# A graph layer on eight cores: supports one group ahead, scaling late, the own block inside the stream, gathers from row 6144, and 56 rows to a partition

## The chip, the cores and the metric

The kernel runs as one program on all 8 cores of a Trainium2 chip (cores 0 to 3 are one die, 4 to 7 the other). Nothing is exchanged between the cores: each has its own 1024 rows of the result. The time is that of the device for one execution, taken by the slowest core, in microseconds (us), and the figure compared is the median over runs.

## The reference

```python
x, adj: (8192, 128), (8192, 8192) float32    # adj: diagonal, and elsewhere nonzero with chance 0.000244
a_hat = adjacency + jnp.eye(8192)
dinv = jnp.sum(a_hat, axis=1) ** (-0.5)
a_norm = dinv[:, None] * a_hat * dinv[None, :]
support = x @ W.T + b
x = _layernorm(x + a_norm @ support, axis=-1)
```

So an output row needs the row sum (degree) of its own row, and, for every nonzero of its row, x and the degree of the row that the nonzero points to. A degree is a sum over all 8192 columns of a row.

## The kernel before, in words

A core owns 1024 rows (8 tiles of 128). Its input `own_t` holds the transposed strip: 7168 rows (all that it does not own, and one of zeros) of 1024 numbers, 4 KB each. A row of `own_t` that is all zeros is never needed. Of the others the core needs the whole row of the adjacency (for its degree) and x; both lie in four arrays `rest0` to `rest3`, 2080 numbers of a row in each.

**Stage one, the stream.** SyncE (SP) loads `own_t` in 28 batches of 1 MB (B = 2 rows for each of 128 partitions) into a ring of four, `c_ring`; a slot is refilled when ScalarE (ACT) has taken the absolute sums of its rows (L381, `found`), VectorE (DVE) has added its first 768 columns into `own_sum` (L462, `own_added`), and TensorE (PE) has counted the last 256 columns (L638, `c_counted`). In `own_t[b*256:(b+1)*256]` partition p has rows 2p and 2p+1 of the batch, so a batch is one contiguous MB. After each window of four batches (1024 rows) the nonzero rows are numbered: DVE `mark`, PE `rank_rows`, DVE `number` (one-hot tiles `group_hot` and `slot_hot`), PE `index_rows` (L633), DVE `list_rows` (L454, L456), which writes row numbers into `row_at` and raises `at_ready`. On each engine these calls stand at fixed steps of the next window's batches: `rank_rows` at step 0, `number` and `index_rows` at step 1, `list_rows` at step 2. `BOUND` says how many groups of 128 rows are closed after each window. After the 28 batches SP issues the own diagonal block (`own_block`, 4 MB in four DMAs, L273), which DVE and PE add and count too; then come the own degrees (`own_deg`), the supports of the own rows, and `own_base`.

**Stage two, the groups.** 13 groups of up to 128 listed rows. For each, GpSimd (POOL) issues five indirect DMAs: a row of `own_t` into `t_ring` (four slots, L318), and four parts into `a_ring` (three groups by four parts, L329); rows past the end of the list are skipped. `gather(g)` first waits until window `max(window_of(g), FIRST_GATHER)` is listed, with FIRST_GATHER = 4 (row 5120). It waits then for `multiplied` of group g-4 (the t slot) and, for each part, for the sums of group g-3 and for its transposition. DVE and ACT each sum a share of every part (L517, L391, `sum_part`). PE turns x and multiplies it by W (`make_support`, L693, L697), DVE adds the bias (`add_bias`, L524), POOL takes degree to the power -0.5 (`root`, L336), DVE scales (`scale`, L532), PE multiplies (L685, 16 matmuls, and 16 more for the own block in the first eight groups). POOL runs `root(g-3)` only behind the five issues of `gather(g)`. On DVE the order for a group is parts 0 to 2, bias, part 3, then `scale` at once, which waits for POOL's root; on PE it is `multiply(g)`, then `make_support(g+1)`.

**Stage three.** The layernorm over `ps_out` and four stores. `extra_groups` is a branch taken only if more than 13 groups are needed.

Of the kernel before, what the change touches and what calls it, by code (L numbers as in the profile page):

```python
# [40 lines left out]
FIRST_GATHER = 4  # L41
# [17 lines left out]
def build_program():  # L59
# [9 lines left out]
    with ExitStack() as ctx:  # L69
# [170 lines left out]

        def closed(w):
            return BOUND[w] if w < len(BOUND) else ALL_GROUPS
# [43 lines left out]
        def _(pool):  # L286
# [13 lines left out]
            nc.gpsimd.iota(row_no[:], pattern=[[B * P, BATCHES], [1, B]], base=-REST, channel_multiplier=B,  # L300
# [7 lines left out]
            for k in range(GRING * H):  # L308
                nc.gpsimd.memset(a_ring[:, k], 0.0).then_inc(ring_zeroed, 1)  # L309
# [104 lines left out]
        def _(dve):  # L414
# [43 lines left out]
            def add(b, tiles):  # L458

                if b >= 1:  # L460
                    dve.wait_ge(own_added, b)
                nc.vector.tensor_tensor(own_sum[:], own_sum[:], tiles[:, :, 0:VC], ALU.add).then_inc(own_added, 1)  # L462

            dve.wait_ge(const_set, 12)
            for b in range(BATCHES):
                dve.wait_ge(*c_landed(b))
                add(b, c_ring[:, b % CRING])
                w, step = b // WB - 1, b % WB
                if w >= 0:
# [4 lines left out]
                    if step == 2:  # L474
                        list_rows(w)
            mark(W - 1)
            for b in range(OWN_BATCHES):
                dve.wait_ge(own_in[b], 16)
                add(BATCHES + b, own_block[:, b * B:(b + 1) * B])
                if b == 0:  # L480
                    number(W - 1)
                if b == 1:
                    list_rows(W - 1)
            dve.wait_ge(first_ready, W)
            nc.vector.tensor_copy(extra_count[:], first_rank[:, W:W + 1]).then_inc(count_ready, 1)
# [3 lines left out]
            dve.wait_ge(const_in, 32)  # L489
            for n in range(2):  # L490
                dve.wait_ge(own_sup_done, n + 1)
                half = slice(n * OT // 2, (n + 1) * OT // 2)
                nc.vector.tensor_tensor(own_support[:, half], ps_own_sup[n][:].rearrange("p (k f) -> p k f", f=F),
                                        bias[:].unsqueeze(1).to_broadcast([P, OT // 2, F]), ALU.add)\
                  .then_inc(own_sup_ready, 1)
            dve.wait_ge(own_summed, 1)
            nc.vector.tensor_scalar(own_deg[:], ps_own_deg, 1.0, None, ALU.add).then_inc(own_deg_ready, 1)

# [27 lines left out]
            def scale(g):  # L526
# [35 lines left out]
            for g in range(GROUPS):  # L562
                sum_part(g, 0)
                sum_part(g, 1)
                sum_part(g, 2)
                if g == 0:
                    sum_part(g, 3)
                    own_base()
                    add_bias(g)
                else:  # L570
                    add_bias(g)
                    sum_part(g, 3)
                scale(g)
                if g == EXTRA_AT:
                    extra_groups(dve, extra_group)

# [34 lines left out]
        def _(pe):  # L611
# [32 lines left out]
            for b in range(BATCHES):  # L644
# [109 lines left out]
```

## Time and profile before

| | |
|---|---|
| median of 3 runs | 327.58 us (327.05 to 328.32) |
| the profiled execution | 327.95 us |
| its longest span, core 2 | 326.4 us |
| spans of the eight cores | 320.3 to 326.4 us |
| TensorE busy | 168.8 us (52%) |
| VectorE busy | 156.0 us (48%) |
| ScalarE busy | 127.1 us (39%) |
| GpSimd busy | 111.0 us (34%) |
| moved by the DMA engines, core 2 | 92.77 MB, mean 284 GB/s |

The profile has one page for the slowest core and answers for all cores. The busy share of an engine is over the whole span, which has stages of very different kind. The DMA line of the page gives the mean busy share of the core's 16 DMA engines in 40 equal slices, and GB/s what they moved. The granted clock of TensorE is 1.0 (of 2.4 GHz) through the stream and between 0.5 and 0.8 in the second stage.

### The profile page before, as it was taken

To read this page: it belongs to the slowest core of one execution; us is meant where nothing else is said; L and a number is where in the kernel's file an instruction comes from. 1 tells how busy PE (TensorE), PEld (TensorE's weight loads), DVE (VectorE), ACT (ScalarE), POOL (GpSimd) and SP (SyncE) were. 2 spreads that over 40 slices of the span, in tenths; PEclk is the share of its full clock that TensorE was granted. 3 is DMA by queue.
4 is the path that set the end of the run, shared out by engine and by line. 5 is a ranking of instruction groups with operands and counts; after the bars stand their busy time and mean duration, and the time that the engine had idled before them with its cause. 6 is when DMAs were issued, how large, how long until landed. Compare 5 with 4: busy or idle time off the path is not lost.

```text
span 326.4 us, 3232 instructions; the slowest of 8 cores (320.3 to 326.4 us)
## 1 busy us (share of the span) xinstructions
PE 168.8 (52%) x864; PEld 158.7 (49%) x864; DVE 156.0 (48%) x235; ACT 127.1 (39%) x238; POOL 111.0 (34%) x113
## 2 busy tenths in 40 slices
PE   0640697597967815226454725618347252545570
PEld 0640697597966815226443624617447152544440
DVE  0661786768669414223763452424510541546642
ACT  0860856665765400002705145052350325315532
POOL 8991000000008872000465254352452236240012
PEclk9999999999999999999858778586575659556596
DMA  7989749998999999999999999999999999993002
GB/s 184 306 271 302 284 182 292 293 300 295 318 308 286 311 331 330 333 347 311 320 313 333 353 308 333 335 336 325 327 347 324 339 328 333 337 326 104 0 0 64
DMA packets 16919, 92.77 MB, mean 284 GB/s; under 512 B 2196, under 2 KB 4500, under 8 KB 7188
## 3 DMA queue, kind: packets, MB, share of 16 engines
q0 software_dynamic: 9360, 57.77, 53.7%
q1 hardware_dynamic: 7536, 34.74, 34.0%
q8 instruction: 9, 0.15, 0.2%
q14 instruction: 14, 0.11, 0.1%
HBM read 96.40 MB, written 0.52 MB: 297 GB/s over the span
## 4 chain that ended last, share of the span: by engine, by line
PE 32%; DMA 30%; issue 16%; POOL 8%; DVE 6%; ACT 3%; SPq 1%; POOLq 1%; DVEq 1%; ACTq 0%
PE ps_out L685 19%; DMA c_ring<-own_t 16%; DMA own_block<-own_cols 14%; POOL a_ring L329 6%; PE ps_out L638 5%; PE ps_idx L633 4%; POOL dinv L336 2%; DVE parts L517 2%; PE ps_out L712 1%; DVE support L532 1%; ACT a_ring L391 1%; DVE group_hot L447 1%; ACT junk L381 1%; PE ps_turn L667 1%; PE ps_turn L693 1%
## 5 line engine op out<-in xcount | busy, mean ns | idle before, releaser
L685 PE MATMUL ps_out<-support,t_ring 128*128 128x128 f32 x208 | 45.0, 404 | 60.5 <-DVE support L532 60.5
L381 ACT ACTIVATE junk<-c_ring 128x1024 bf16<-128x1024 f32 x56 | 58.7, 1048 | 44.0 <-DMA c_ring<-own_t 44.0
L685 PEld LDWEIGHTS ps_out<-support,t_ring 128*128 128x128 f32 x208 | 42.1, 309 | 63.8 <-issue 63.8
L329 POOL DMA_INDIRECT a_ring<-rest,row_at x52 | 59.8, 1149 | 28.8 <-PE ps_turn L693 15.4
L462 DVE TENSOR_TENSOR own_sum<-own_sum,c_ring 128x1536 f32<-128x1536 f32 x28 | 49.2, 1757 | 28.5 <-DMA c_ring<-own_t 27.7
L517 DVE TENSOR_REDUCE parts<-a_ring 128x1 f32<-128x960 f32 (+1 forms) x52 | 56.4, 1128 | 6.2 <-issue 6.2
L638 PE MATMUL ps_out<-one,c_ring 128*128 128x1 f32 x224 | 50.2, 351 | 17.6 <-DMA c_ring<-own_t 17.6
L638 PEld LDWEIGHTS ps_out<-one,c_ring 128*128 128x128 f32 x224 | 49.5, 331 | 18.1 <-issue 18.1
L391 ACT ACTIVATE a_ring<-a_ring 128x1120 f32<-128x1120 f32 (+1 forms) x52 | 57.7, 1114 | 0.0
L318 POOL DMA_INDIRECT t_ring<-own_t,row_at x13 | 14.3, 1099 | 118.9 <-DVE row_at L456 72.3
L398 ACT COPY x_t<-ps_turn 128x128 f32<-128x128 f32 x13 | 3.5, 266 | 98.4 <-PE ps_turn L693 98.4
L633 PE MATMUL ps_idx<-group_hot,own_support 128*128 128x56 f32 x112 | 25.4, 421 | 19.5 <-DVE group_hot L447 19.5
L633 PEld LDWEIGHTS ps_idx<-group_hot,own_support 128*128 128x128 f32 x112 | 24.4, 330 | 19.9 <-issue 19.9
L524 DVE TENSOR_TENSOR support<-ps_sup,bias 128x128 f32<-128x128 f32 x13 | 3.8, 291 | 43.8 <-PE ps_sup L697 43.8
L309 POOL MEMSET a_ring<- 128x2080 f32 x12 | 21.4, 1923 | 0.0
L532 DVE TENSOR_SCALAR support<-support,dinv 128x128 f32<-128x128 f32 x13 | 3.7, 286 | 36.7 <-POOL dinv L336 36.7
L685 PE MATMUL ps_out<-own_support,own_block 128*128 128x128 f32 x128 | 19.9, 322 | 0.0
L685 PEld LDWEIGHTS ps_out<-own_support,own_block 128*128 128x128 f32 x128 | 19.8, 244 | 0.0
L462 DVE TENSOR_TENSOR own_sum<-own_sum,own_block 128x1536 f32<-128x1536 f32 x4 | 7.0, 1758 | 25.1 <-DMA own_block<-own_cols 25.1
L638 PE MATMUL ps_out<-one,own_block 128*128 128x1 f32 x32 | 7.4, 351 | 20.7 <-DMA own_block<-own_cols 20.7
L638 PEld LDWEIGHTS ps_out<-one,own_block 128*128 128x128 f32 x32 | 7.1, 328 | 21.0 <-issue 21.0
L386 ACT COPY junk<-ps_turn 128x512 f32<-128x512 f32 x2 | 1.2, 586 | 38.3 <-PE ps_turn L667 38.3
(76 smaller groups left out, 139.0 us busy)
## 6 DMA issues: line engine op xcount, KB each, us to landing
c_ring<-own_t SPq DMA_DIRECT2D x28, 1024.0 KB, 9.9
own_block<-own_cols SPq DMA_DIRECT2D x4, 1024.0 KB, 34.3
a_ring<-rest,row_at POOLq DMA_INDIRECT x52, 18.7
base<-x_own SPq DMA_DIRECT2D x1, 512.0 KB, 14.7
out<-base SPq DMA_DIRECT2D x4, 128.0 KB, 1.8
t_ring<-own_t,row_at POOLq DMA_INDIRECT x13, 15.5
w_t_sb<-w_t SPq DMA_DIRECT2D x1, 64.0 KB, 9.4
bias<-b SPq DMA_DIRECT2D x1, 64.0 KB, 10.4
```

The source lines that it names most:

```text
L309: nc.gpsimd.memset(a_ring[:, k], 0.0).then_inc(ring_zeroed, 1)
L318: nc.gpsimd.indirect_dma_start(out=t_rows(g), out_offset=None, in_=own_t, in_offset=bass.IndirectOffsetOnAxis(ap=row_at[:, g:g + 1], axis= ...
L329: nc.gpsimd.indirect_dma_start(out=a_part(g, h), out_offset=None, in_=rest[h], in_offset=bass.IndirectOffsetOnAxis(ap=row_at[:, g:g + 1], ...
L336: nc.gpsimd.tensor_tensor(dinv[:, g:g + 1], deg[:, g:g + 1], neg_half[:, 0:1], ALU.pow)\
L381: nc.scalar.activation(junk[:, k % 2], c_tile(k), ACT.Abs, accum_out=col_abs[:, k:k + 1])\
L391: nc.scalar.activation(share, share, ACT.Copy, accum_out=parts[:, g, H + h:H + h + 1])\
L462: nc.vector.tensor_tensor(own_sum[:], own_sum[:], tiles[:, :, 0:VC], ALU.add).then_inc(own_added, 1)
L517: nc.vector.tensor_reduce(parts[:, g, h:h + 1], a_part(g, h)[:, START[h]:START[h] + V_COLS[h]], AX_X, ALU.add)\
L532: nc.vector.tensor_scalar(support[:, g % 2], support[:, g % 2], dinv[:, g:g + 1], None, ALU.mult)\
L633: done = nc.tensor.matmul(ps_idx, slot_hot[:, t], group_hot[:, t], start=t == 0, stop=t == WT - 1)
L638: done = nc.tensor.matmul(ps_own_deg[:, r:r + 1], tile[:, r * P:(r + 1) * P], one[:], start=False, stop=last and r == tiles[-1])
L685: done = nc.tensor.matmul(own_rows(r), columns[:, r * P:(r + 1) * P], s, start=False, stop=last and r % 2 == 1)
```

## The change

Five things:

- **Order of rows.** Partition p streams rows 56p to 56p+55 of `own_t`, two in each batch, instead of two rows out of each contiguous MB. The size of a DMA and the 8 KB that each partition takes are the same; the partitions' pieces of a batch now lie 56 rows (224 KB) apart. `row_no` follows.
- **Own block inside the stream.** The four own DMAs are issued behind batches 8, 12, 16 and 20, and added and counted behind batches 11, 15, 19 and 23. The own degrees come before the last window's listing.
- **Later steps and gathers.** `index_rows` goes from step 1 to 2, `list_rows` from 2 to 3; FIRST_GATHER from 4 to 5, so that the first gather waits for the listing at batch 27, the last.
- **Supports one group ahead.** PE makes the support of g+1 before it multiplies group g.
- **Scaling late.** DVE sums part 3 and the degree of g-1, then parts 0 and 1 of group g, and only then scales g-1.

DVE also zeroes four of the twelve `a_ring` parts that POOL zeroed, and the own supports and `own_base` come behind parts 0 and 1 of group 0.

```diff
-FIRST_GATHER = 4
+FIRST_GATHER = 5
+OWN_LOAD = (8, 12, 16, 20)
+OWN_ADD = (11, 15, 19, 23)
+DVE_ZEROES = 4
...
+        def added(b):
+
+            return b + 1 + sum(at < b for at in OWN_ADD)
...
-                    sp.wait_ge(own_added, b - CRING + 1)
+                    sp.wait_ge(own_added, added(b - CRING))
...
-                             own_t[b * B * P:(b + 1) * B * P].rearrange("(p k) i -> p k i", k=B))\
+                             own_t[0:REST].rearrange("(p b k) i -> p b k i", p=P, k=B)[:, b])\
...
-            for b in range(OWN_BATCHES):
-                sp.dma_start(own_block[:, b * B:(b + 1) * B],
-                             own_cols[b * B * P:(b + 1) * B * P].rearrange("(k p) i -> p k i", p=P))\
-                  .then_inc(own_in[b], 16)
+                if b in OWN_LOAD:
+                    n = OWN_LOAD.index(b)
+                    sp.dma_start(own_block[:, n * B:(n + 1) * B],
+                                 own_cols[n * B * P:(n + 1) * B * P].rearrange("(k p) i -> p k i", p=P))\
+                      .then_inc(own_in[n], 16)
...
-            for k in range(GRING * H):
+            for k in range(DVE_ZEROES, GRING * H):
                 nc.gpsimd.memset(a_ring[:, k], 0.0).then_inc(ring_zeroed, 1)
...
                     if step == 1:
                         number(w)
-                    if step == 2:
+                    if step == 3:
                         list_rows(w)
+                if b in OWN_ADD:
+                    n = OWN_ADD.index(b)
+                    dve.wait_ge(own_in[n], 16)
+                    add(added(b), own_block[:, n * B:(n + 1) * B])
             mark(W - 1)
...
+            def add_parts(g):
                 dve.wait_ge(v_summed, (g + 1) * H)
                 dve.wait_ge(a_summed, (g + 1) * H)
                 nc.vector.tensor_reduce(deg[:, g:g + 1], parts[:, g], AX_X, ALU.add).then_inc(deg_ready, 1)
+
+            def scale(g):
                 dve.wait_ge(dinv_ready, g + 1)
...
             for g in range(GROUPS):
                 sum_part(g, 0)
                 sum_part(g, 1)
+                if g == 0:
+                    own_supports()
+                    own_base()
+                else:
+                    scale(g - 1)
                 sum_part(g, 2)
-                if g == 0:
-                    sum_part(g, 3)
-                    own_base()
-                    add_bias(g)
-                else:
-                    add_bias(g)
-                    sum_part(g, 3)
-                scale(g)
-                if g == EXTRA_AT:
+                add_bias(g)
+                if g == EXTRA_AT + 1:
                     extra_groups(dve, extra_group)
+                sum_part(g, 3)
+                add_parts(g)
+            scale(GROUPS - 1)
...
                     if step == 0:
                         rank_rows(w)
-                    if step == 1:
+                    if step == 2:
                         index_rows(w)
...
             rank_rows(W - 1)
-            for b in range(OWN_BATCHES):
-                pe.wait_ge(own_in[b], 16)
-                for k in range(B):
-                    count_columns(own_block[:, b * B + k], range(DVE_TILES, OT))
-                if b == 0:
-                    index_rows(W - 1)
+            pe.wait_ge(own_joined, B - 1)
+            count_columns(own_sum[:, 0], range(DVE_TILES), last=True).then_inc(own_summed, 1)
+            index_rows(W - 1)
...
             for g in range(GROUPS - 1):
+                make_support(g + 1)
                 pe.wait_ge(s_ready, g + 1)
                 pe.wait_ge(*t_landed(g))
                 multiply(t_rows(g), support[:, g % 2], range(OT)).then_inc(multiplied, 1)
...
-                make_support(g + 1)
```

## Rows read from the trace of the kernel before

**Rows 1.** The page of core 2: its span, and DMA busy and GB/s in 40 slices.
```profile
span 326.4 us, 3232 instructions; the slowest of 8 cores (320.3 to 326.4 us)
...
DMA  7989749998999999999999999999999999993002
GB/s 184 306 271 302 284 182 292 293 300 295 318 308 286 311 331 330 333 347 311 320 313 333 353 308 333 335 336 325 327 347 324 339 328 333 337 326 104 0 0 64
```

**Rows 2.** The view of all cores: span and mean granted clock.
```profile
core 2: 326.4 us, clock 0.835
core 3: 323.2 us, clock 0.828
```

**Rows 3.** The DMA queues of core 3: packets, MB, share of 16 engines.
```profile
q0 software_dynamic: 9360, 61.27, 56.7%
q1 hardware_dynamic: 7536, 34.74, 34.0%
```

**Rows 4.** Stretches of core 3: engines' busy us, clock, DMA share, GB/s last.
```profile
0.00:33.00 33.00, 10.52 (x55) 10.15 (x55) 12.62 (x8) 13.00 (x22) 25.05 (x30) 1.00 0.90 277
33.00:48.00 15.00, 11.71 (x64) 11.56 (x63) 11.98 (x21) 10.87 (x21) 0.00 (x0) 1.00 0.61 228
48.00:100.00 52.00, 40.77 (x217) 40.52 (x218) 38.53 (x55) 32.19 (x60) 3.15 (x2) 1.00 0.99 302
...
165.00:296.00 131.00, 64.72 (x329) 59.71 (x328) 50.74 (x73) 46.91 (x90) 52.35 (x57) 0.67 1.00 331
296.00:304.00 8.00, 4.08 (x18) 3.44 (x17) 4.26 (x7) 4.69 (x9) 0.54 (x1) 0.50 0.82 333
```

**Rows 5.** The same view of core 2, one stretch.
```profile
296.00:304.00 8.00, 4.73 (x19) 4.09 (x19) 4.26 (x7) 4.33 (x10) 0.55 (x1) 0.56 0.10 30
```

**Rows 6.** Timeline of core 2, PE's index matmuls of a window: start, length, idle before.
```profile
93.02 3.63 PE L633 MATMUL ps_idx<-group_hot,own_support 128*128 128x56 f32 x16 [3.00 <-DVE group_hot L447]
```

**Rows 7.** Timeline of core 2 where the gathers begin.
```profile
97.08 0.17 DVE L456 CAST row_at<-row_sum 128x2 uint32<-128x2 f32 x1
...
98.20 1.89 POOL L318 DMA_INDIRECT t_ring<-own_t,row_at  x1 [72.27 <-DVE row_at L456]
...
100.39 1.35 POOL L329 DMA_INDIRECT a_ring<-rest,row_at  x1 [0.30 <-issue]
...
101.23 1.76 DVE L462 TENSOR_TENSOR own_sum<-own_sum,c_ring 128x1536 f32<-128x1536 f32 x1 [0.21 <-DMA c_ring<-own_t]
```

**Rows 8.** Timeline of core 2, a whole cycle of a group.
```profile
206.66 3.75 PE L685 MATMUL ps_out<-support,t_ring 128*128 128x128 f32 x16 [5.96 <-DVE support L532]
...
211.21 1.04 POOL L318 DMA_INDIRECT t_ring<-own_t,row_at  x1 [5.35 <-PE ps_out L685]
...
213.71 1.00 POOL L329 DMA_INDIRECT a_ring<-rest,row_at  x1 [1.47 <-PE ps_turn L693]
...
218.65 0.57 POOL L336 TENSOR_TENSOR dinv<-deg,neg_half 128x1 f32<-128x1 f32 x1
219.40 0.28 DVE L532 TENSOR_SCALAR support<-support,dinv 128x128 f32<-128x128 f32 x1 [3.46 <-POOL dinv L336]
...
219.94 3.75 PE L685 MATMUL ps_out<-support,t_ring 128*128 128x128 f32 x16 [5.86 <-DVE support L532]
```

**Rows 9.** Gathers of core 2 issued in 175 to 190: time to landing.
```profile
DMA to landing us min/median/max: 10.2/14.8/17.2
```

**Rows 10.** The same for those issued in 217 to 230.
```profile
DMA to landing us min/median/max: 17.5/20.1/22.2
```

**Rows 11.** The last gathers of core 3: count, length, starts, then time to landing.
```profile
L329 POOL DMA_INDIRECT a_ring<-rest,row_at x2: 990/992/993, 283.2 to 284.4; - x2
...
DMA to landing us min/median/max: 20.7/21.2/21.7
```

**Rows 12.** Timeline of core 3, last group, part 3 and its multiplication.
```profile
309.11 1.13 ACT L391 ACTIVATE a_ring<-a_ring 128x1120 f32<-128x1120 f32 x1
...
311.99 2.02 PE L685 MATMUL ps_out<-support,t_ring 128*128 128x128 f32 x16 [0.57 <-DVE support L532]
```

**Rows 13.** Timeline of core 2 at the start of the groups.
```profile
158.63 1.67 POOL L362 TENSOR_TENSOR own_dinv<-own_deg,neg_half 128x8 f32<-128x8 f32 x1 [34.21 <-DVE own_deg L497]
...
165.27 1.23 DVE L513 TENSOR_TENSOR base<-base,own_support 128x1024 f32<-128x1024 f32 x1 [0.17 <-DVE base L509]
```

More of the change, by code:

```diff
@@ L299, in _ @@
             nc.gpsimd.iota(group_no[:], pattern=[[1, ALL_GROUPS]], base=0, channel_multiplier=0).then_inc(const_set, 1)
-            nc.gpsimd.iota(row_no[:], pattern=[[B * P, BATCHES], [1, B]], base=-REST, channel_multiplier=B,
+            nc.gpsimd.iota(row_no[:], pattern=[[1, TILES]], base=-REST, channel_multiplier=TILES,
                            allow_small_or_imprecise_dtypes=True).then_inc(const_set, 1)
@@ L456, in list_rows, with add @@
                 nc.vector.tensor_copy(row_at[:, new], row_sum[:, new]).then_inc(at_ready, 1)
-            def add(b, tiles):
-                if b >= 1:
-                    dve.wait_ge(own_added, b)
+            def add(n, tiles):
+                if n >= 1:
+                    dve.wait_ge(own_added, n)
                 nc.vector.tensor_tensor(own_sum[:], own_sum[:], tiles[:, :, 0:VC], ALU.add).then_inc(own_added, 1)
+            for k in range(DVE_ZEROES):
+                nc.vector.memset(a_ring[:, k], 0.0).then_inc(ring_zeroed, 1)
             dve.wait_ge(const_set, 12)
@@ L466, in _ @@
                 dve.wait_ge(*c_landed(b))
-                add(b, c_ring[:, b % CRING])
+                add(added(b) - 1, c_ring[:, b % CRING])
                 w, step = b // WB - 1, b % WB
@@ L488, in _, with own_supports @@
                 nc.vector.tensor_tensor(own_sum[:, 0], own_sum[:, 0], own_sum[:, k], ALU.add).then_inc(own_joined, 1)
[L489 to L495, printed above, removed]
+            number(W - 1)
             dve.wait_ge(own_summed, 1)
             nc.vector.tensor_scalar(own_deg[:], ps_own_deg, 1.0, None, ALU.add).then_inc(own_deg_ready, 1)
+            dve.wait_ge(first_ready, W)
+            nc.vector.tensor_copy(extra_count[:], first_rank[:, W:W + 1]).then_inc(count_ready, 1)
+            list_rows(W - 1)
+            def own_supports():
+                dve.wait_ge(const_in, 32)
+                for n in range(2):
+                    dve.wait_ge(own_sup_done, n + 1)
+                    half = slice(n * OT // 2, (n + 1) * OT // 2)
+                    nc.vector.tensor_tensor(own_support[:, half], ps_own_sup[n][:].rearrange("p (k f) -> p k f", f=F),
+                                            bias[:].unsqueeze(1).to_broadcast([P, OT // 2, F]), ALU.add)\
+                      .then_inc(own_sup_ready, 1)
             def own_base():
@@ L652, in _ @@
                         rank_rows(w)
-                    if step == 1:
+                    if step == 2:
                         index_rows(w)
-            rank_rows(W - 1)
-            for b in range(OWN_BATCHES):
-                pe.wait_ge(own_in[b], 16)
-                for k in range(B):
-                    count_columns(own_block[:, b * B + k], range(DVE_TILES, OT))
-                if b == 0:
-                    index_rows(W - 1)
+                if b in OWN_ADD:
+                    n = OWN_ADD.index(b)
+                    pe.wait_ge(own_in[n], 16)
+                    for k in range(B):
+                        count_columns(own_block[:, n * B + k], range(DVE_TILES, OT))
+            rank_rows(W - 1)
+            pe.wait_ge(own_joined, B - 1)
+            count_columns(own_sum[:, 0], range(DVE_TILES), last=True).then_inc(own_summed, 1)
+            index_rows(W - 1)
             pe.wait_ge(base_in, 16)
@@ L679, in _ @@
                 done.then_inc(own_sup_done, 1)
-            pe.wait_ge(own_joined, B - 1)
-            count_columns(own_sum[:, 0], range(DVE_TILES), last=True).then_inc(own_summed, 1)
             def multiply(columns, s, tiles, last=False):
```

10 lines of the change are left out of this document (2 added, 8 removed).

## The prediction

> **What bounds the kernel now.** I read the page first. Its DMA line [rows 1] stands at 8 or 9 tenths almost without a break from the sixth slice to the 36th, while no engine is busy for more than about half of the span; the reader should see a kernel bound by transfers, with two weak places, slices five and six (284 and 182 GB/s), and a tail of four slices in which next to nothing moves. The view of all cores comes next [rows 2]: core 2 ends last at 326.4 us, core 3 3.2 us earlier. The DMA queues [rows 3] and the stretches [rows 4] then say how core 3 spends its time. It has gathered 61.27 MB and moved 34.74 MB on SP's queue, of which 0.52 MB (4 x 128 KB) are the stores at the end; with 0.26 MB of instructions it loads 95.75 MB. Summing rate times length over the stretches, this is reached at 304 us: the DMA engines were saturated up to there (331 GB/s at share 1.00, then 333). The chain of waits begins after it. Core 2 has done moving before 296 us [rows 5], and its 326.4 is set by something else, its consumers, about 30 us behind.
>
> So there are two kinds of core. On core 2 the tail is long because three groups stand summed or unsummed in the ring when the last gather lands. On core 3, among those with the most rows, transfers last 8 us longer and the tail is short: its last parts are issued up to 284.4 us and land 20.7 us or more later, at about 305.2 [rows 11]; the core ends 18.0 us after that.
>
> Are the consumers or the DMA slower in between? A full group is 128 rows of 37,376 bytes (8320 numbers in four parts, 1024 in t), 4.78 MB, 14.5 us at 331 GB/s [rows 4]. The consumers' cycle is 219.94 - 206.66 = 13.3 us [rows 8], a closed loop: multiplication, t gather, part gathers, root, scaling, multiplication. It never waits for a landed part. It began late (the own block landed last), with the ring full, and gains 1.2 us on the DMA in each group; the time from issue to landing grows from 14.8 to 20.1 us [rows 9, 10], as it must when slots come free sooner than the DMA fills them. Thirteen groups are too few to catch up. That lag is what core 2 pays in its tail.
>
> **The change part by part, on core 3.** The sum is one of transfers: stream, gap, gathers, tail.
>
> *Stream.* Without stores 34.22 MB go on SP's queue, with instructions 34.48 MB. Up to 33 us nothing changes: 33 x 277 GB/s = 9.14 MB [rows 4]. 25.34 MB remain, now with no gather beside them. At what rate? The lower bound is 302 GB/s, what the stream does now between 48 and 100 us; the upper is 331, what the same engines do in the gathers [rows 4]. The weak stretch 33:48 (228 GB/s, DMA share 0.61) should go: there PE stood 3.0 us in each window for `group_hot`, then ran 3.63 us of index matmuls ahead of the next count [rows 6], so a slot came free late. With `index_rows` a step later that wait is covered by a count, and the own DMAs need no slot, so they fill holes. But between 48 and 100 us the share is already 0.99, so little is to be gained there. I take 310, nearer to the row of the stream itself: 25.34 / 0.310 = 81.7 us, and the stream ends at 114.7. With 302 it is 116.9, with 331 109.6. The own adds (4 x 1.76 us on DVE, rows 7) lie inside: a window of 5.24 MB lasts 16.9 us at 310, DVE works about 13 of them (five adds of 1.76, and about 4 for numbering).
>
> *Gap.* All of the stream has now landed when the first gather may go, so what stands between is paid on an idle DMA: the add of batch 27 (1.76 us), the listing (0.5), from the written `row_at` at 97.25 to POOL's start at 98.20 (0.95), the issue of the t rows (1.89), [rows 7], and about 1.4 for the last bytes to be acknowledged and the first to move (estimate, from the 1.2 us between 304 and 305.2 of core 3). Sum 6.5. Below, it is 5, if the issue overlaps its own transfer; above, 8, if POOL's part issues (1.35 to 2 us while DVE adds) leave holes. The row that it replaces had no gap: the stream was still loading.
>
> *Gathers.* 61.27 MB at 331 GB/s are 185.1 us, if the ring never runs dry. It holds three groups, 43 us. The 15 first issues take POOL about 23 us (1.0 to 1.9 each with 0.3 between); then `own_dinv` 1.67, and DVE, which stands in `own_base` meanwhile, needs about 4 us more [rows 13]. The third part of `gather(3)` goes about 34 us after the first issue, 9 us before the ring would be dry, and its first two parts go before. `scale` late puts nothing on the path: POOL's loop becomes multiplication 3.75, to t 0.8, five issues 6.4, root 0.6, scaling and starts 1.1, about 12.6 us against 13.3, since part 0 no longer waits 1.47 us for the transposition [rows 8]; it is under 14.5, so each group is multiplied soon after parts 0 and 1 of the next have landed. The slots freed so leave two groups in flight, 28 us of work. Extra waits in this order (PE behind `make_support`, DVE's scale behind two parts) are hidden by that, and cost 2 us a group if the DMA were ever the faster side. The stream of 185.1 us therefore ends at 114.7 + 6.5 + 185.1 = 306.3. Bounds for the rate: 325 and 335, that is +3.4 and -2.3 us.
>
> *Tail.* Landing adds 1.2 (307.5). Then part 3 of the last group is summed at once, and from that ACT instruction to the end core 3 needs 323.2 - 309.11 = 14.1 us [rows 2, 12]; nothing in this is changed. End 321.6 us, against 323.2 before. Core 2, with 57.77 MB, would end its transfers 10.6 us earlier and has about 6 us more behind them, since its last group is nearly empty; it ends near 317, no longer last. DVE's four memsets and the later steps cost nothing: DVE idles until the first batch, and batch 5 is late anyway.
>
> The profiled execution's time is 1.55 us above its longest span, and the median 0.37 below that execution: 321.6 + 1.55 - 0.37 = 322.8 us.
>
> **The rivals.**
> *The stream speeds up fully* (331 GB/s and a gap of 5 us): 5.1 + 1.5 us less, 316.2. For it speaks that the gathers reach this rate on the same engines; against it the share of 0.99 at 302.
> *The stream is slower because of where its rows lie.* The 128 pieces of a batch lie 224 KB apart, not side by side; and the 128 rows of a group are spread over the whole array instead of about 580 rows. No row shows such a pattern in the stream; the gathers, whose pieces of 8 KB lie apart, reach 331, which speaks against it. Place: 25.34 MB of stream. Price: at 270 GB/s 93.9 us instead of 81.7, so 335.0. It decides from 327.6 on, that is 4.8 us later: 25.34 / 86.5 = 293 GB/s.
> The Trainium skill (DMA: Bandwidth & Descriptors, Latency and other measured facts) lists copies whose rate falls with a large power of two as row pitch, 207 GB/s at 512 KiB where a padded 4 MiB pitch gave 214. 224 KB is no power of two and smaller; by that ratio the stream would take 2.8 us longer, 325.6.
> *The later start of the gathers costs what it seems to.* The first now goes 20 us later. If the consumers and not the DMA set the pace (a cycle above 14.5, say 15.2, because POOL's issues take 1.35 each), the lag of 12 x 0.7 = 8 us falls into the tail: 331. Against it: POOL's issues are at 1.00 in the whole second stage [rows 8].
> *Only the tail of core 2 goes,* and core 3 keeps its 323.2, since what the weak stretch gives back the gap takes: 323.2 + 1.2 = 324.4. This is the forecast with the lower stream rate (302: 325.0).
>
> **How the numbers follow.** Forecast, with stream rates 302 to 320: 0.55 (own range 319 to 326). Full stream rate: 0.17, 316. Slower by place of rows: 0.13, 327 to 335. Consumers' pace: 0.07, 331. The change does something else, for the better or worse: 0.08. The range 315.5 to 331 leaves out the worst of the pitch case and half of the last. A measurement of this kernel tells about 0.5% from no change, that is 325.9 and 329.2. Faster: nine tenths of the first, all of the second, a few of the others: 0.71. Same: 0.14, from the upper end of the first and the lower end of the pitch case. Slower: 0.15.
>
> **What would show it.** In the profile after, the weak slices five and six should fill; the DMA should drop to nothing for one slice at most near 115 us, and stand full from there until about 306 on the cores with the most rows; DVE should now wait for landed `a_ring` parts, which it never did; the last core should be one with many rows (1 or 3), not core 2; and from the last landing to the end should be about 14 us. It is wrong if the stream ends well off 115 us, if the gap is not 5 to 8 us, if the gathers' rate moves from 331, or if PE or POOL and not landings end the waits in the groups.

## The result, and the profile after

The changed kernel takes 333.15 us (median of 4 runs, 332.48 to 333.78) where the kernel before took 327.49 beside it: 1.0168 of it, 95% interval 1.0135 to 1.0201. It is slower by 5.7 us. Forecast were 322.8 us and a range up to 331.0. In the profiled execution all eight cores lie between 324.8 and 330.9 us; the slowest there is core 3, one with many rows, and it is core 3 that the prediction added up.

The page of core 3, the changed kernel: span, the DMA's busy tenths and GB/s in 40 slices of 8.3 us.

```profile
span 330.9 us, 3232 instructions; the slowest of 8 cores (324.8 to 330.9 us)
...
DMA  7999999999999339999999999999999999999602
GB/s 216 309 306 313 303 331 319 311 320 340 315 341 298 123 95 304 308 306 338 310 317 317 312 319 330 318 322 345 298 340 313 326 318 327 324 314 338 279 6 63
```

Two things stand out against [rows 1]. The weak slices five and six are full. And there is a hole in slices 14 and 15, behind which the slices read 298 to 345, mostly below 330.

The stretches of core 3, changed kernel (columns as in [rows 4]; DMA share and GB/s are the last two):

```profile
33.00:48.00 15.00, 10.87 (x58) 10.68 (x58) 10.24 (x15) 8.73 (x16) 0.00 (x0) 1.00 0.96 306
48.00:100.00 52.00, 41.35 (x214) 40.82 (x214) 40.47 (x56) 30.14 (x55) 0.00 (x0) 1.00 1.00 328
110.00:111.00 1.00, 1.00 (x6) 1.00 (x6) 0.90 (x6) 1.00 (x3) 0.00 (x0) 1.00 0.61 221
112.00:118.00 6.00, 5.49 (x27) 5.43 (x26) 5.33 (x9) 1.83 (x4) 0.00 (x0) 1.00 0.00 0
120.00:121.00 1.00, 1.00 (x7) 1.00 (x6) 1.00 (x2) 0.00 (x0) 1.00 (x1) 1.00 0.69 102
130.00:313.00 183.00, 73.21 (x359) 66.70 (x358) 68.26 (x93) 62.60 (x113) 65.20 (x70) 0.71 0.98 320
```

The stream, 228 and 302 GB/s before [rows 4], now runs at 306 and 328. Its last byte moves at about 110.6 us, the first of a gather at about 120.3: a gap of 9.7 us. Then 61.27 MB take until about 313, 318 GB/s on the mean.

The chain of waits through the gap, timeline of core 3 (start, length, idle before it and its releaser):

```profile
104.23 1.06 ACT L390 ACTIVATE junk<-c_ring 128x1024 bf16<-128x1024 f32 x1 [0.70 <-DMA c_ring<-own_t]
...
104.59 1.76 DVE L471 TENSOR_TENSOR own_sum<-own_sum,own_block 128x1536 f32<-128x1536 f32 x1
...
111.64 1.06 ACT L390 ACTIVATE junk<-c_ring 128x1024 bf16<-128x1024 f32 x1 [0.32 <-DMA c_ring<-own_t]
...
112.34 0.62 DVE L456 TENSOR_TENSOR group_hot<-group_hot,marked_no 128x448 f32<-128x448 f32 x1
...
112.88 3.62 DVE L471 TENSOR_TENSOR own_sum<-own_sum,c_ring 128x1536 f32<-128x1536 f32 x2
...
113.22 3.63 PE L648 MATMUL ps_idx<-group_hot,own_support 128*128 128x56 f32 x16 [0.51 <-DVE group_hot L456]
...
116.96 0.21 DVE L463 TENSOR_TENSOR row_sum<-row_sum,ps_idx 128x56 f32<-128x56 f32 x1 [0.47 <-PE ps_idx L648]
117.28 0.15 DVE L465 CAST row_at<-row_sum 128x1 uint32<-128x1 f32 x1
...
118.38 1.20 POOL L327 DMA_INDIRECT t_ring<-own_t,row_at  x1 [99.84 <-DVE row_at L465]
```

The last batch has landed by 111.64 us, but DVE is two batches behind: the numbering of the window ends at 112.96, and only then come the adds of batches 26 and 27. When batch 24 has landed (104.23) DVE still has the last own add of 1.76 us ahead of it, and the numbering follows; from there to the listing DVE waits for no batch. PE's index matmuls wait for that numbering too (113.22 to 116.85), and the listing waits for them. The forecast had one add between the last landing and the listing.

Who waited for whom, core 3:

```profile
ACT a_ring L400 <- DMA a_ring<-rest,row_at: 115.4, 48, 5.1
DVE parts L529 <- DMA a_ring<-rest,row_at: 101.9, 46, 4.8
```

No such line stood in the kernel before, whose cycle waited for no landed part [rows 8]. The consumers have caught up, and the DMA alone sets the pace. Issue to landing of a part is now 39.7 us in the median where it was 19.3 on this core, so parts are issued long before the DMA gets to them.

The end of core 3:

```profile
313.74 3.62 PE L700 MATMUL ps_out<-support,t_ring 128*128 128x128 f32 x16
...
315.94 1.14 ACT L400 ACTIVATE a_ring<-a_ring 128x1120 f32<-128x1120 f32 x1 [0.97 <-DMA a_ring<-rest,row_at]
...
317.15 2.78 PE L745 MATMUL ps_turn<-own_block,ident 128*128 128x512 f32 x6
...
317.58 0.54 POOL L345 TENSOR_TENSOR dinv<-deg,neg_half 128x1 f32<-128x1 f32 x1 [8.88 <-DVE deg L541]
318.30 0.29 DVE L546 TENSOR_SCALAR support<-support,dinv 128x128 f32<-128x128 f32 x1 [0.86 <-POOL dinv L345]
...
319.77 1.95 PE L700 MATMUL ps_out<-support,t_ring 128*128 128x128 f32 x16
```

From the last ScalarE sum to the end are 330.9 - 315.94 = 15.0 us on core 3, and 16.6 to 17.9 us on the seven others; in the kernel before it is 14.1 or 14.2 on all eight. Between the scaling (over at 318.6) and the last multiplication (319.77) PE is still in six warming matmuls (they write `ps_turn`, and nothing reads the result), which had to wait for group 11.

**The sum, term by term, core 3:**

| term | forecast | measured | difference |
|---|---|---|---|
| stream's data ended | 114.7 | 110.6 | -4.1 |
| gap | 6.5 | 9.7 | +3.2 |
| gathers, 61.27 MB | 185.1 (331 GB/s) | 192.8 (318) | +7.7 |
| to the last sum | 1.2 | 2.8 | +1.6 |
| tail | 14.1 | 15.0 | +0.9 |
| end of the span | 321.6 | 330.9 | +9.3 |

### The profile page after: what moved, and what is told of

Read it like the earlier page. It is cut to its first block, busy times and chain, and to the rows that moved or that the text cites. A ratio compares the mean times of both kernels' runs of the same rounds, so it can differ in the third digit from the quotient of the medians.

```text
span 330.9 us, 3232 instructions; the slowest of 8 cores (324.8 to 330.9 us)
## 1 busy us (share of the span) xinstructions
PE 171.3 (52%) x864; PEld 161.6 (49%) x864; DVE 162.9 (49%) x239; ACT 131.4 (40%) x238; POOL 95.7 (29%) x109
## 3 DMA queue, kind: packets, MB, share of 16 engines
q0 software_dynamic: 9360, 61.27, 57.1%
## 4 chain that ended last, share of the span: by engine, by line
DMA 65%; issue 12%; PE 8%; DVE 7%; ACT 3%; POOL 1%; SPq 1%; POOLq 0%; DVEq 0%; another core or an unknown queue 0%; ACTq 0%
DMA a_ring<-rest,row_at 44%; DMA c_ring<-own_t 21%; PE ps_idx L648 3%; PE ps_out L700 2%; ACT a_ring L400 2%; DVE own_sum L471 2%; DVE a_ring L474 2%; ACT junk L390 1%; PE ps_out L653 1%; POOL a_ring L338 1%; PE ps_turn L745 1%; DVE group_hot L456 1%; DVE group_hot L448 1%; PE ps_sup L712 0%; DVE own_support L507 0%
## 5 line engine op out<-in xcount | busy, mean ns | idle before, releaser
L529 DVE TENSOR_REDUCE parts<-a_ring 128x1 f32<-128x960 f32 (+1 forms) x52 | 59.1, 1137 | 113.4 <-DMA a_ring<-rest,row_at 101.9
L338 POOL DMA_INDIRECT a_ring<-rest,row_at x52 | 52.5, 1009 | 16.1 <-issue 15.5
L712 PE MATMUL ps_sup<-w_t_sb,x_t 128*128 128x128 f32 x26 | 10.0, 487 | 49.0 <-ACT x_t L407 48.5
L708 PE MATMUL ps_turn<-ident,a_ring 128*128 128x128 f32 x13 | 5.2, 400 | 56.0 <-DMA a_ring<-rest,row_at 44.4
L712 PEld LDWEIGHTS ps_sup<-w_t_sb,x_t 128*128 128x128 f32 x26 | 6.5, 311 | 52.3 <-issue 52.3
L708 PEld LDWEIGHTS ps_turn<-ident,a_ring 128*128 128x128 f32 x13 | 2.3, 173 | 58.3 <-issue 58.2
L345 POOL TENSOR_TENSOR dinv<-deg,neg_half 128x1 f32<-128x1 f32 x13 | 7.4, 571 | 33.3 <-DVE deg L541 33.1
L318 POOL MEMSET a_ring<- 128x2080 f32 x8 | 14.3, 1914 | 0.0
L390 ACT ACTIVATION_READ_ACCUMULATOR junk<-c_ring 128x1 f32 x56 | 10.4, 186 | 0.0
L400 ACT ACTIVATION_READ_ACCUMULATOR a_ring<-a_ring 128x1 f32 x52 | 9.7, 186 | 0.0
## 6 DMA issues: line engine op xcount, KB each, us to landing
a_ring<-rest,row_at POOLq DMA_INDIRECT x52, 39.7
```

Source lines behind the costliest of these rows:

```text
L338: nc.gpsimd.indirect_dma_start(out=a_part(g, h), out_offset=None, in_=rest[h], in_offset=bass.IndirectOffsetOnAxis(ap=row_at[:, g:g + 1], ...
L390: nc.scalar.activation(junk[:, k % 2], c_tile(k), ACT.Abs, accum_out=col_abs[:, k:k + 1])\
L400: nc.scalar.activation(share, share, ACT.Copy, accum_out=parts[:, g, H + h:H + h + 1])\
L529: nc.vector.tensor_reduce(parts[:, g, h:h + 1], a_part(g, h)[:, START[h]:START[h] + V_COLS[h]], AX_X, ALU.add)\
L708: nc.tensor.transpose(ps_turn[:, 0:P], a_part(g, 0)[:, 0:F], ident[:]).then_inc(x_turned, 1)
L712: nc.tensor.matmul(ps_sup[:, 0:F], x_t[:], w_t[:], start=True, stop=True).then_inc(sup_done, 1)
```

## The experiments

The ratio is to the kernel before, run on the same chip in the same group of runs, with its 95% interval. GB/s are those of core 3 in 48 to 100 us (stream) and 165 to 280 us (gathers). In that last stretch the kernel before has 331 and the changed kernel 322. These two traces come from another group of runs than those below, where dense gathers read 335 to 339 and the changed kernel 327; whether the chip makes that offset is not shown, so rates are best compared among the runs below.

**The order of rows undone.** In the changed kernel:
```diff
-                             own_t[0:REST].rearrange("(p b k) i -> p b k i", p=P, k=B)[:, b])\
+                             own_t[b * B * P:(b + 1) * B * P].rearrange("(p k) i -> p k i", k=B))\
...
-            nc.gpsimd.iota(row_no[:], pattern=[[1, TILES]], base=-REST, channel_multiplier=TILES,
+            nc.gpsimd.iota(row_no[:], pattern=[[B * P, BATCHES], [1, B]], base=-REST, channel_multiplier=B,
```


> The changed kernel with the old order of rows alone (a batch is one contiguous MB again, and a group's 128 rows lie close together). Changed kernel: 333.15 us; its gathers moved about 320 GB/s on core 3 where the kernel before had 331. Theory 1, the rate of the gathers fell because the rows of a group are now spread over the whole array: the gathers return to about 331 GB/s, 6 to 7 us less, so 326 to 327.5; the stream stays at 325 to 332. Theory 2, the rate fell because of how the gathers are issued (20 ahead with nothing beside them, all cores in step): no change, 332 to 334. Theory 3, the new order sped the stream up (302 to 327 GB/s): the stream falls back to about 305, its end comes 6 us later, 336 to 339.

Measured: 323.8 us, 0.991 (0.9881 to 0.994). Stream 331 GB/s, gathers 337. Theory 1 holds; the stream does not need the new order (theory 3 falls), nor does the issue pattern slow the gathers (theory 2 falls). The kernel went from slower than before to faster by this edit alone, and lies below the 326 to 327.5 us expected, since the gathers reach more than 331.

**The order of rows alone,** in the kernel before (the reverse edit).


> The kernel before with the new order of rows alone. Theory 1 (spread rows gather slower): gather stretches of core 3 fall from 331 to about 321, heavy cores end their transfers 6 us later; core 2 is bound by its consumers and stays; 329 to 332. Theory 2 (issue pattern): 327 to 328, unchanged. Theory 3 (the order speeds the stream): the stretch 48 to 100 rises from 302 to about 325 GB/s and the time falls by 3 to 4 us.

Measured: 328.87 us, 1.0067 (1.0034 to 1.0099). Gathers 324 GB/s on core 3 where before has 331. The sign is theory 1's, the size at its low end; that the consumers hide a part there is likely, but not shown. Theory 3 had foretold a faster stream. Core 3 does read 318 GB/s instead of 302, but 205 instead of 228 in 33 to 48 us, and over the eight cores 48 to 98 us read 300 to 323 where before has 299 to 314.

**The gathers one window earlier.**
```diff
-FIRST_GATHER = 5
+FIRST_GATHER = 4
```


> The changed kernel with the gathers let go one window earlier (row 5120). In the changed kernel the DMA stands nearly idle from 110 to 121 us on core 3, since the first gather waits for the listing behind the last batch. If that hole is a loss in full, this version fills it with four batches still in the stream and gains 10 to 11 us: 322 to 324. Rival: the bytes then share the engines and the stream slows, the own degrees come later, and the gathers stop with a full ring, so most is given back: 329 to 333.

Measured: 319.3 us, 0.9778 (0.9723 to 0.9833), against 1.0168 and 1.0113 of the changed kernel: 11 to 13 us. The hole is gone; core 3:

```profile
110.00:120.00 10.00, 8.98 (x51) 8.84 (x50) 8.80 (x16) 2.19 (x4) 8.38 (x7) 1.00 0.99 294
```

It was a loss in full, and here even more than the 9.7 us of its width on core 3.

**The second stage of before in the changed kernel.**
```diff
-                else:
-                    scale(g - 1)
...
-            scale(GROUPS - 1)
+                scale(g)
...
-                make_support(g + 1)
                 pe.wait_ge(s_ready, g + 1)
...
+                make_support(g + 1)
```
(The branch for extra groups goes back with it.)


> The changed kernel with the order of the second stage of before (support behind the multiplication, scaling at once behind the parts). The claim is that the DMA sets the pace of the second stage on the heavy cores and either order is hidden: 332.5 to 334, with a tail from the last landing that is 0 to 3 us longer. Rival: with the closed cycle of 13.3 us and extra waits for landed parts inside it the old order falls behind, slots come free later and the time grows by over 5 us: above 338.

Measured: 330.61 us, 1.0134 (1.0077 to 1.0191). Not slower, and by the medians a little faster than the changed kernel; unclear by itself, taken up below. From the last ScalarE sum to the end are 14.1 to 15.6 us over the eight cores, where the changed kernel has 15.0 to 17.9.

**The changed kernel again,** beside the next two.


> The changed kernel once more, beside the others of this group, so that each is compared on one chip. Every theory: 1.017 of the kernel before, 332 to 334 if that takes 327.5.

Measured: 332.39 us, 1.0113 (1.0056 to 1.017). Gathers 327 GB/s on core 3. So two measurements of the same kernel put it at 1.011 and 1.017.

**Pitch or spread.** The new order does two things: it moves a batch's pieces 224 KB apart in the stream, and a group's rows far apart in the gathers. A second copy of the strip, laid out on its own, parts them.
```diff
+    own_s = nc.dram_tensor("own_s", [REST, OWN], F32, kind="ExternalInput").ap()
...
+                             own_s[0:REST].rearrange("(p b k) i -> p b k i", p=P, k=B)[:, b])\
...
+        own_s = np.ascontiguousarray(rest_t.reshape(BATCHES, P, B, OWN).transpose(1, 0, 2, 3)).reshape(REST, OWN)
```
with the old `row_no`: the stream at the pitch, the gathers dense.


> The changed kernel, with the stream reading a copy of the strip that is laid out so that the 128 pieces of a batch still lie 224 KB apart but hold the rows of the old order; the listed rows, and so the gathers, are those of the old order (a group's 128 rows close together). Theory A, the price is in the gathers of spread rows: as with the old order of rows altogether, 0.99 of before, 323 to 325, gathers at 337 GB/s. Theory B, the price comes through the stream's pitch: as the changed kernel, 331 to 334.

Measured: 325.33 us, 0.992 (0.9887 to 0.9953). Stream 334, gathers 339 GB/s:

```profile
48.00:100.00 52.00, 41.04 (x214) 40.57 (x214) 40.46 (x56) 29.96 (x55) 0.00 (x0) 1.00 0.99 334
165.00:280.00 115.00, 50.48 (x267) 47.49 (x267) 41.18 (x57) 40.54 (x73) 44.76 (x48) 0.69 0.99 339
```

The pitch costs the stream nothing.

The counterpart reads contiguous MBs of a copy in the new order, with the new `row_no`.


> The counterpart: the stream reads contiguous MBs out of a copy laid out for it, but lists the rows of the new order, so the gathers fetch rows spread over the whole array. Theory A: gathers at about 321 GB/s as in the changed kernel, 331 to 334. Theory B: 323 to 326.

Measured: 331.86 us, 1.0124 (1.0072 to 1.0175). Stream 335, gathers 326 GB/s. The price is in the gathers.

**Both gains together:** old order of rows and FIRST_GATHER = 4.


> The changed kernel with the old order of rows and the gathers from row 5120. If the order of rows (9 us) and the hole ahead of the first gather (11 to 13 us) are separate losses, both gains add up: 319.3 minus 61 MB x (1/322 - 1/337 us per KB) = 8.5 us, so 311 to 313, 0.955 of before. If they are one loss seen twice (the later start only mattered because the gathers were slow), 317 to 319.

Measured: 314.85 us, 0.9603 (0.9564 to 0.9641). Most of both adds up (0.9778 times 0.991 / 1.014 would be 0.956); a little is lost.

**Is it distance?** Contiguous stream of a copy in random order, with the row numbers from a table.
```diff
+                if b == 0:
+                    sp.dma_start(row_no[:], no_in).then_inc(table_in, 16)
...
+        table = np.random.default_rng(c).permutation(np.arange(-REST, 0))
+        own_s = np.ascontiguousarray(rest_t[table])
```


> As the kernel whose stream is contiguous and whose gathers are spread (1.012 of before, gathers at 326 GB/s), but the streamed copy holds the rows in a random order, and their numbers come from a table. The rows of a group are then spread over the array as widely, at random distances instead of multiples of 56 rows. If the distance as such costs (rows far apart), the gathers stay at 322 to 327 GB/s and the time at 1.01 to 1.02 of before. If the regular step of 56 rows (224 KB in the strip, 455 KB in the other arrays) is what costs, they return to 335 or more and the time to 0.99.

Measured: 322.98 us, 0.9857 (0.9805 to 0.9909). Gathers 337 GB/s: as fast as dense. Distance as such costs nothing, and the first explanation ("spread over the whole array") was too coarse. The same stretch, 165 to 280 us of core 3, first with the step of 56 rows and contiguous stream, then with random rows:

```profile
165.00:280.00 115.00, 48.41 (x249) 45.24 (x248) 39.46 (x54) 38.88 (x70) 44.76 (x48) 0.68 0.99 326
```

```profile
165.00:280.00 115.00, 47.62 (x255) 44.42 (x254) 40.93 (x57) 40.11 (x72) 44.96 (x49) 0.72 1.00 337
```

The engines' work and the DMA share are alike; only the last column differs.

**Another regular step.** The same with a table in which neighbours lie 57 rows apart, and one with 32.
```diff
+        table = np.resize(np.arange(-REST, 0), 57 * REST)[::57].reshape(BATCHES, B, P).transpose(0, 2, 1).reshape(-1)
```
```diff
+        table = np.arange(-REST, 0).reshape(224, 32).T.reshape(BATCHES, B, P).transpose(0, 2, 1).reshape(-1)
```


> As the version with random rows (0.986 of before, gathers at 337 GB/s): contiguous stream, row numbers from a table, gathers from row 6144. Here neighbours in a group lie a multiple of 57 rows apart instead of 56 (0.5 MB in the four arrays, 228 KB in the strip). If any regular step slows the gathers: 1.01 of before and 322 to 327 GB/s. If the size of the step does (56 rows are a multiple of 32 KB in the strip, 57 are not): 0.985 to 0.99, 335 or more.

> The same with a step of 32 rows, 128 KB in the strip and 260 KB in the other arrays, both with more factors of two than 56 rows have. If factors of two in the step are the cost, this is slower than with 56: 1.02 or more of before, gathers under 320 GB/s. If it is something else about 56, 0.985 to 1.01.

Measured: 322.49 us, 0.9899 (0.9871 to 0.9926), gathers 336 GB/s with 57; 322.49 us, 0.9893 (0.9866 to 0.992), 337 GB/s with 32. First 57, then 32:

```profile
165.00:280.00 115.00, 50.30 (x259) 46.80 (x258) 40.76 (x56) 40.11 (x72) 44.74 (x48) 0.67 1.00 336
165.00:280.00 115.00, 48.08 (x261) 44.89 (x260) 42.01 (x58) 41.33 (x74) 44.74 (x48) 0.70 1.00 337
```

These two regular steps are harmless, and so are the many factors of two of 32. Both explanations fall. What is left is that the mapping with 56 rows, on which each partition has a block of rows of its own, costs 6 to 9 us (the ratio is higher by 0.018 to 0.027 in the pairs above) and three others do not. All eight cores agree: in 165 to 280 us every trace with 56 rows reads 319 to 329 GB/s on each core, and those of the changed kernel and its variants with any other mapping 333 to 340. A table with the step of 56 was not run, so that it is the step and not the way in which the numbers are made is likely, but not shown: the contiguous stream with 56 differs from these three by its table, and numbers made without a table in the dense order gave 337 to 339.

**What filled the stream?** First the steps alone, in the kernel before:
```diff
-                    if step == 2:
+                    if step == 3:
                         list_rows(w)
...
-                    if step == 1:
+                    if step == 2:
                         index_rows(w)
```


> The kernel before with index_rows at step 2 and list_rows at step 3, alone. In the changed kernel the stream runs at 306 to 326 GB/s in 33 to 48 us (228 before) and 328 to 335 in 48 to 100 us (302 before). If PE's wait for group_hot in front of the counts held the stream, as the prediction says, this alone brings both stretches most of the way (over 315), but the gathers start one batch later: 322 to 326. If the gain came from the own DMAs that need no ring slot, the stream stays near 302 to 308 and the time at 327 to 328.

Measured: 317.35 us, 0.97 (0.9654 to 0.9747). Two moved calls of the change are worth 3%, more than the expectation. Core 3:

```profile
33.00:48.00 15.00, 12.43 (x67) 12.41 (x67) 13.24 (x23) 11.27 (x23) 0.00 (x0) 1.00 0.86 283
48.00:100.00 52.00, 45.82 (x246) 45.43 (x247) 42.95 (x62) 35.67 (x65) 8.70 (x7) 1.00 1.00 337
```

The kernel before has 228 and 302 there [rows 4]. Between 59 and 98 us PE's index matmuls now start with no wait:

```profile
84.49 3.64 PE L633 MATMUL ps_idx<-group_hot,own_support 128*128 128x56 f32 x16
```

where in the kernel before there were 3.0 us of idle PE ahead of it [rows 6].

Then the own block inside the stream, with the steps of before (old rows, FIRST_GATHER = 4, old second stage):


> The version with the old order of rows, gathers from row 5120 and the second stage of before, whose index_rows and list_rows are put back to steps 1 and 2: what is left of the change is the own block inside the stream. If the own DMAs fill the stream's holes, the stretch 48 to 100 us is at 325 GB/s or more and the time near 316 to 318. If PE's wait is what held the stream, it is at 300 to 310, and the time at 319 to 322.

Measured: 316.31 us, 0.966 (0.9613 to 0.9707). Stream 299 GB/s in 33 to 48 us and 329 in 48 to 100 us, although PE still waits 2.4 to 3.1 us before each index. Either part alone brings the stream most of the way; both together read 323 and 334 and take 0.9537 (the next run). Why either is enough is argued, not shown: the ring has four slots, and both a slot that comes free sooner and a transfer that needs none leave more to do for the DMA.

**The order of the groups,** old rows and FIRST_GATHER = 4 throughout. First with the second stage of before:


> The best version so far (old order of rows, gathers from row 5120, 314.85 us, 0.960 of before) with the second stage of before: support behind the multiplication, scaling at once. Claim: with the DMA saturated, the order of the groups is worth only what it takes off the tail: 314 to 318, that is 0 to 1% slower. Rival: the old closed cycle of 13.3 us with waits for landed parts inside it lags and the tail of the kernel before comes back: 320 or more.

Measured: 311.33 us, 0.9537 (0.9494 to 0.958). Against the expectation this is faster than with the new one (0.9603), so the pair was run again on one chip, with a third from which the warming matmuls are taken:
```diff
-WARM = 3
+WARM = 0
```


> Old order of rows, gathers from row 5120, new order of the groups, once more (0.960 before), beside its counterpart on one chip. In its trace core 5 ends last although its last part was summed no later: PE is still in the multiplication of group 11 (late, since scaling waits for parts 0 and 1 of group 12) when the last root is taken, then runs the six warming matmuls (2.9 us) and only then the last multiplication. If the new order costs through this tail, this is 1 to 3 us slower than the counterpart; if the earlier difference was chance, the two agree within 1 us.

> The counterpart with the old order of the groups (0.954 before): 0.952 to 0.956 of before, with 14.0 to 14.1 us from the last ScalarE sum to the end on every core, since the warming matmuls run while the last parts are still summed.

> As the first of this group, without the six warming matmuls. If they stand in the way of the last multiplication, the tail falls to about 14 us and the time to that of the counterpart (0.954), with the last 16 matmuls perhaps 1 to 2 us longer at the lower granted clock, which the layernorm partly hides. If the tail is long for another reason, nothing changes: 0.960.

Measured: new order 314.16 us, 0.9598 (0.9566 to 0.963); old order 312.25, 0.9529 (0.9491 to 0.9566); new order without warming matmuls 311.36, 0.95 (0.9468 to 0.9531). From the last ScalarE sum to the end of the span are 15.3 to 16.9 us over the eight cores in the first, 14.0 to 15.2 in the second, 14.0 to 15.4 in the third. The end of core 5, in the first run of the new order:

```profile
295.43 3.62 PE L700 MATMUL ps_out<-support,t_ring 128*128 128x128 f32 x16
295.80 1.14 ACT L400 ACTIVATE a_ring<-a_ring 128x1120 f32<-128x1120 f32 x1
...
297.64 0.54 POOL L345 TENSOR_TENSOR dinv<-deg,neg_half 128x1 f32<-128x1 f32 x1 [5.99 <-DVE deg L541]
298.37 0.29 DVE L546 TENSOR_SCALAR support<-support,dinv 128x128 f32<-128x128 f32 x1 [0.86 <-POOL dinv L345]
298.85 2.88 PE L745 MATMUL ps_turn<-own_block,ident 128*128 128x512 f32 x6
301.56 0.61 PE L700 MATMUL ps_out<-support,t_ring 128*128 128x128 f32 x4
```

and of the same core with the old order:

```profile
290.34 3.41 PE L698 MATMUL ps_out<-support,t_ring 128*128 128x128 f32 x16 [5.75 <-DVE support L546]
...
294.82 2.75 PE L740 MATMUL ps_turn<-own_block,ident 128*128 128x512 f32 x6
...
297.70 0.28 DVE L546 TENSOR_SCALAR support<-support,dinv 128x128 f32<-128x128 f32 x1 [0.86 <-POOL dinv L345]
298.14 2.02 PE L698 MATMUL ps_out<-support,t_ring 128*128 128x128 f32 x16 [0.57 <-DVE support L546]
```

Scaling group 11 late makes its multiplication late. It ends when the last root is already under way, and the warming matmuls, meant to run in PE's idle time, run after it and in front of the last multiplication. There the last scaled support waits 2.9 us. Without them the new order has the old one's tail. The new order costs 2 to 3 us, taking the warming matmuls out gives as much back, and then no gain of it is seen either. The old order without them was not run.

**The gathers from row 4096,** old rows, old second stage, FIRST_GATHER = 3.


> The best version (old rows, old order of groups) with the gathers let go one window earlier still, from row 4096. In 100 to 120 us its stream and gathers moved only 300 to 315 GB/s; if more outstanding work helps there, 1 to 2 us less than the counterpart. If all hangs on bytes and the ring of three groups, no change; if the stream is slowed so that the own degrees come after the ring is full, 1 to 4 us more.

Measured: 318.67 us, 0.9724 (0.9688 to 0.9759), 6 us slower than with 4, and more than the 1 to 4 us of the expectation. The DMA is full through 100 to 120 us (331 to 336 GB/s), but on core 3 its last bytes move at about 294 us with 3 and with 4 alike, and the end comes 7 us later. Its page, core 3:

```profile
DMA  6989999999999999999999999999999999998002
```

The own degrees are there at 136.2 us (120.2 with 4), and the first multiplication of a group starts at 156.7 (140.4 with 4): the first three groups are issued, and POOL then waits 21.5 us for the degrees, probably because the stream, on which they depend, now shares the engines for longer. The consumers start a whole lag behind and wait for no landed part. The tail of the kernel before is back: 22 us lie between the last bytes and the end, and the multiplications of the last two groups (296.46 and 304.67) fall into them. An early start pays only as far as the consumers can follow.

## Why the prediction was wrong, point by point

**What bounds the kernel:** right. Core 3, by its DMA, was the core to add up; what core 2 has behind its last bytes went from 28 to 22 us, as forecast; DVE and ACT now wait for landed parts; the closed cycle no longer shows.

**The stream:** the mechanism was right, its size not. I argued that at a share of 0.99 little was to be gained and took 310 GB/s; 320 came on the mean from 33 to 110.6 us, 328 between 48 and 100 us, and 285 instead of 277 up to 33 us, in all 4.1 us better than forecast. A share near 1 does not tell the rate: in the same stretch the stream ran at 302 with 0.99 [rows 4] and at 337 with 1.00 (`before_steps`). This miss was lucky: it hid 4.1 of the 13.4 us by which the other terms came out too long.

**The gap,** priced at 6.5 us, was 9.7. The step that failed is "the add of batch 27, the listing". DVE came two batches late to the end, with an own add and the numbering still to do after batch 24 had landed; and the index matmuls, moved to batch 26, now stood behind the end of the stream with nothing to hide them. From the last bytes to the written `row_at` went 6.8 us. I had put DVE's 13 us of work in a 16.9 us window and taken that for no backlog. That was an average; the last window's work came in one lump. No run took the own adds out, so how the 3.2 us divide between them and the moved index matmuls is read from the trace alone.

**The gathers,** the largest miss: 192.8 us and not 185.1. The step that failed is the rate, "bounds 325 and 335", taken from gathers of the old order. The new order moved 322 GB/s in 165 to 280 us, and 318 over the whole term, since its first and last microseconds run below the steady rate, which the sum had left out: with the old rows the same term still took 186 us (about 119 to 305) at a steady 337. I weighed the new order of rows as a risk for the stream, and mentioned the gathers' rows in one clause, with the sentence that spaced pieces reach 331 anyway. That row showed another spacing. 61.27 MB depend on it, and 25.34 MB on the stream: the dispute was about the smaller term. The rival "slower because of where its rows lie" had the right cause and the wrong place; its price was worked out only for the stream, where the pitch turned out to cost nothing (334 GB/s).

The row of the Trainium skill that was set beside it (DMA: Bandwidth & Descriptors, Latency and other measured facts) lists copies between HBM tensors that slow down at large powers of two as row pitch. The runs agree in so far as 224 KB, no power of two, did not slow the stream (334 GB/s). A step of 32 rows, 128 KB in the strip, left the gathers at 337 GB/s while 56 rows took them to 326, so factors of two in the step do not explain the price of 56.

**Scaling late and supports ahead,** "put nothing on the path": wrong by 2 to 3 us, the tail's 14.1 being 15.0 on core 3 and up to 17.9 elsewhere. I followed the new order through a steady group and not through the last one, and wrote of the tail that "nothing in this is changed". The warming matmuls were in the code, between the last two multiplications.

**The later start as a loss:** its rival was refused for the right reason, since POOL's issues and the consumers are not what it costs. But the forecast let the hole pass as 6.5 us against a gain that, as `before_steps` shows (0.97), is to be had without it. Where each part stands can be read from one chain of runs, each against the kernel before. Steps and own block inside, with the small moves that go with them: 0.9537, about -15 us. With the new order of the groups: 0.9603, +2 us. With the first gather a window later: 0.991, +10 us. With the 56 rows, the changed kernel: 1.0113 and 1.0168, +7 to +8 us. So the parts that concern the stream gave 15 us back, and the other three took more than that. The prediction had put the later gathers at a gap of 6.5 us, and the price of the groups' order and of the 56 rows in the gathers at nothing. These runs come from several groups on different chips, so each step is uncertain by 1 to 2 us.

The best version, with old order of rows, FIRST_GATHER = 4, the rest of the change and no warming matmuls, takes 311.36 us, 5% less than the kernel before; with the old order of the groups and the warming matmuls it is 311.33 and 312.25, which the runs don't tell apart.

## What to carry to other kernels

When a kernel is bound by its transfers, price a new order of data on every transfer that takes its addresses from it, first on the one with the most bytes. Ask of a start that is put off what the DMA engines do until then; if the answer is nothing, its width is a loss in full, unless the consumers lag by more. And walk a reordered loop through its last round: what was put into the idle time of the old order may stand in the way of the new one.

## What the runs showed of the hardware

- The same gathers (parts of 8320 bytes and rows of 4 KB) ran on core 3 at 335 to 339 GB/s with dense rows (331 in the kernel before), 337 with random rows, 336 with a step of 57, 337 with 32 and 322 to 327 with blocks of 56 rows to a partition, at a DMA share of 0.99 to 1.00 in each. Why 56 is open.
- A DMA share of 0.99 was seen at 302 GB/s (the kernel before) and at 334 (`pitch_only`) in the same stretch of the stream, so the share alone does not tell the rate.
